# An expert layer after a graph product: the first layer's weights as stationary operand, pairs of tiles as moving operand

## The chip, the cores and the metric

One core of one Trainium2 chip. The metric is the device time of one execution in microseconds (us); times before are a median of three runs. All times of the profile count from the first instruction of the profiled execution.

## The reference, cut to what matters

12,500 rows of 256 values. Each row is normalised and multiplied by a sparse 256 x 256 matrix, whose entries come from the edges (src, dst) that lie within the first 256 nodes; the product is added to the row. Then an expert layer with 8 experts follows, of which each row takes two:

```python
D = 256; H = 512; E = 8; K = 2
logits = jnp.einsum('bsd,de->bse', xn, Wr) + br
top_vals, top_idx = jax.lax.top_k(logits, K)
w = jax.nn.softmax(top_vals, axis=-1)
for e in range(E):
    h = jax.nn.gelu(jnp.einsum('bsd,dh->bsh', xn, W1[e]) + b1[e], approximate=False)
    y_e = jnp.einsum('bsh,hd->bsd', h, W2[e]) + b2[e]
    y = y + y_e * w_full[..., e, None]
```

The result is x plus both terms. Products are made in three parts to keep precision: each factor is split into a high part (fp32r) and the rest, and high x high, high x low and low x high are added.

## The kernel before, in words

One core's five queues are written out by hand and meet at semaphores. The program has three stages.

**Start, to about 100 us.** SP loads src and dst as 125 rows of 1,700 numbers each (L343). VectorE makes a key of every edge (L776 to L780), TensorE turns the keys, and the few edges that count are picked; meanwhile the weights are loaded, split into high and low parts (w1h, w1l, w2h, w2l, resident for all eight experts) and b1 is joined with the normalisation's shift (b1row).

**Routing, to about 440 us.** 98 tiles of 128 rows in 14 groups of 7: normalise, multiply with the table, add, normalise again, route. GpSimd scatters every normalised row twice (L538) into `slots`, a DRAM buffer in which each expert's rows lie one behind the other; a row carries its number, its first expert and its weights (260 values). SP turns the x tiles over (L362 to L368: stores a finished one, loads the next but one).

**Expert stage.** The slots are worked through in 105 pairs of 128-row tiles; a pair has one expert, whose number is read from a table into a register. For each tile:

- SP loads 128 slot rows (`load_z`, L441), into one of four buffers.
- TensorE turns them (`turn_z`, L709: two transposes); ScalarE copies the high part out (`x_high`), VectorE the low part (`x_low`, L1122).
- `up` (L718): six products, x stationary, W1 moving with 512 columns, so that the tile's rows lie on the partitions. VectorE adds b1 (`h_bias`, L1134), ScalarE does the gelu (L1296).
- `turn_h` (L727): four transposes of the hidden tile, which the second layer needs with its columns on the partitions; ScalarE copies the high part, VectorE the low part (`h_low`, L1128).
- `down` (L736): twelve products, h stationary, W2 moving with 256 columns; VectorE adds b2 (`y_bias`, L1140), ScalarE multiplies by the weight (`y_scale`, L1309).
- GpSimd scatters the tile into `out` with addition (`scatter_add`, L556), by the row numbers that VectorE prepared (`meta`, L1113 to L1116).

The two rows of one node may stand in one pair's neighbours, so the scatters of a pair wait for those of the pair before:

```python
if b == 0:
    for c in range(2):
        wait_apart(pool, y_out[c], 32 * i + 16 * (u // 2), pool_passed)
```

The order on each engine is that of `tile_step`; on TensorE turn_z(u+3), up(u+2), turn_h(u+1), down(u); on VectorE x_low(u+3), h_bias(u+2), meta(u+1), h_low(u+1), y_bias(u). A loop round holds four tiles.

Of the kernel before, what the change touches and what calls it, by code (L numbers as in the profile page):

```python
# [23 lines left out]
ELAST = ECOLS - (EBLK - 1) * P  # L24
HALF = 2
# [24 lines left out]
ZB = 4  # L50
# [53 lines left out]
def build(nc, x, src, dst, edge_weight, gamma, beta, Wr, br, W1, b1, W2, b2, out):  # L104
    ctx = ExitStack()
    with ctx:
# [11 lines left out]
        w1h = sb("w1h", [P, E, KD, H], F32R)  # L118
        w1l = sb("w1l", [P, E, KD, H], F32R)
# [3 lines left out]
        XG = G * D  # L123
        arena_x = sb("arena_x", [P, 3 * XG], F32)
        arena_z = sb("arena_z", [P, 2 * G * ROW], F32)
        stage_more = sb("stage_more", [P, H], F32)
        xg = [arena_x[:, b * XG:(b + 1) * XG].rearrange("p (s d) -> p s d", s=G) for b in range(2)]
        xn = arena_x[:, 2 * XG:3 * XG].rearrange("p (s d) -> p s d", s=G)
        stage = [arena_z[:, i * H:(i + 1) * H] for i in range(3)] + [stage_more[:, :]]
        scaled = [arena_z[:, 3 * H:4 * H], arena_x[:, 2 * XG + 4 * D:2 * XG + 4 * D + H]]  # L130
        betb = arena_z[:, 4 * H:4 * H + KD * P].rearrange("p (k m) -> p k m", k=KD)

        table_id = arena_x[:, XG:XG + KD * D].rearrange("p (k d) -> p k d", k=KD)
        newer = arena_x[:, XG + KD * D:XG + 2 * KD * D].bitcast(I32).rearrange("p (k d) -> p k d", k=KD)
        hot_s = [arena_x[:, XG + (4 + i) * D:XG + (5 + i) * D] for i in range(2)]
        later = [arena_x[:, XG + 6 * D + i * P:XG + 6 * D + (i + 1) * P] for i in range(2)]
        hot_d = [arena_x[:, 2 * XG + 2 * i * D:2 * XG + 2 * (i + 1) * D].rearrange("p (a d) -> p a d", a=2) for i in range(2)]
        ECT = EBLK * EROWS
        place_raw = arena_z[0:EROWS, 0:ECOLS].bitcast(I32)
        diag_key = arena_z[:, 5 * H:5 * H + PICK * P].rearrange("p (j n) -> p j n", j=PICK)  # L140
        zg = [arena_z[:, b * G * ROW:(b + 1) * G * ROW].rearrange("p (s d) -> p s d", s=G) for b in range(2)]
        arena_s = sb("arena_s", [P, 2 * ECT], F32)
        score = arena_s[:, 0:ECT]
        junk = arena_s[:, ECT:2 * ECT]
        raw = [arena_x[0:EROWS, 0:ECOLS], arena_x[0:EROWS, ECOLS:2 * ECOLS]]
        key_raw = raw[0]
        diag_no = junk[:, 0:PICK * P].rearrange("p (j n) -> p j n", j=PICK)
        xT = [arena_s[:, 2 * i * D:2 * (i + 1) * D] for i in range(2)]
        zT = [arena_s[:, 4 * D:6 * D], stage_more[:, :]]
        x1g = arena_s[:, 6 * D:6 * D + XG].rearrange("p (s d) -> p s d", s=G)  # L150
        tile_row = arena_s[:, 0:TABLE]
        tmp_t = arena_s[:, TABLE:2 * TABLE]
        zin = [arena_s[:, 4 * D + i * ROW:4 * D + (i + 1) * ROW] for i in range(ZB)]
        EO = 4 * D + ZB * ROW
        ysb = [arena_s[:, EO + i * D:EO + (i + 1) * D] for i in range(ZB)]

        b1all = arena_x[:, 0:E * H].rearrange("p (e h) -> p e h", e=E)
        b2all = arena_z[:, 0:E * D].rearrange("p (e d) -> p e d", e=E)
        hact = [arena_z[:, E * D + i * H:E * D + (i + 1) * H] for i in range(2)]
        ysum = [arena_z[:, E * D + 2 * H + i * D:E * D + 2 * H + (i + 1) * D] for i in range(2)]  # L160

        table = sb("table", [P, KD, D], F32)
# [16 lines left out]
        b1row = sb("b1row", [E, H], F32)  # L179
# [61 lines left out]
        xh = [sb(f"xh{i}", [P, D], F32R) for i in range(2)]  # L241
        xl = [sb(f"xl{i}", [P, D], F32R) for i in range(2)]
        hh = [sb(f"hh{i}", [P, H], F32R) for i in range(2)]
        hl = sb("hl", [P, H], F32R)
        second = [sb(f"second{i}", [P, 1], F32) for i in range(ZB)]
        ywt = [sb(f"ywt{i}", [P, 1], F32) for i in range(ZB)]
        yid = [sb(f"yid{i}", [P, 1], U32) for i in range(ZB)]

# [73 lines left out]
        meta_ready = sem("meta_ready")  # L322
        h_mm = sem("h_mm")
        h_added = sem("h_added")
        h_ready = sem("h_ready")
        hT_mm = sem("hT_mm")
# [4 lines left out]
        y_ready = [sem(f"y_ready{i}") for i in range(2)]  # L331
# [9 lines left out]
        def _(sp):  # L341
            for i, a in enumerate((src, dst)):
                sp.dma_start(raw[i].bitcast(a.dtype), a.rearrange("(p c) -> p c", p=EROWS)).then_inc(raw_in, 16)  # L343
# [63 lines left out]
            with sp.Fori(0, GROUPS // 2 - 2) as i:  # L407
                for u in range(2):
                    turn_over(2 * i + u, u)
# [21 lines left out]
            sp.wait_ge(bias_out, 16)  # L431
            sp.dma_start(b1all, b1_dram.rearrange("(a e) h -> a e h", a=1).to_broadcast([P, E, H])).then_inc(b1_in, 16)
# [4 lines left out]
            def pair_row(i, u):  # L437
                return sp.value_load(tile_i[0:1, 1, bass.ds(2 * i + u // 2, 1)], min_val=0, max_val=SLOTS - PAIR)

            def load_z(r, u):  # L440
                sp.dma_start(zin[u % ZB][:, :], slots[bass.ds(r + P * (u % 2), P), :]).then_inc(z_in[u % ZB], 16)  # L441
# [3 lines left out]
            for u in range(0, ZB, 2):  # L445
                r = pair_row(0, u)
                load_z(r, u)
                load_z(r, u + 1)

            sp.dma_start(b2all, b2.rearrange("(a e) d -> a e d", a=1).to_broadcast([P, E, D])).then_inc(b2_in, 16)  # L450
            def next_z(i, many):
                for u in range(many):
                    if u % 2 == 0:
                        r = pair_row(i, u)
                    sp.wait_ge(zx_mm, ZB * i + u - 3)
                    sp.wait_ge(meta_ready, ZB * i + u - 3)
                    load_z(r, u)
            with sp.Fori(1, NT // ZB) as i:
                next_z(i, ZB)
            next_z(NT // ZB, NT % ZB)  # L460


        @block.gpsimd
        def _(pool):
# [82 lines left out]
            def scatter_add(i, u):  # L547
                b = u % 2
                wait_apart(pool, y_ready[b], 2 * i + u // 2 + 1, pool_passed)
                if b == 0:  # L550
                    for c in range(2):
                        if isinstance(i, int):
                            wait_from(pool, y_out[c], 32 * i + 16 * (u // 2))
                        else:
                            wait_apart(pool, y_out[c], 32 * i + 16 * (u // 2), pool_passed)
# [798 lines left out]
```

## Time and profile before

| | |
|---|---|
| median of three runs | 1201.21 us (1200.22 to 1204.14) |
| the profiled execution: time, span | 1200.61 us, 1198.8 us |
| TensorE busy, instructions | 1017.1 us (85%), 6336 |
| VectorE | 807.4 us (67%), 2833 |
| ScalarE | 621.6 us (52%), 1218 |
| GpSimd | 574.8 us (48%), 489 |
| chain that ended last | PE 70%, DVE 8%, POOL 7%, issue 6%, DMA 4%, ACT 2% |

PE is TensorE, PEld its loading of the stationary operand, DVE VectorE, ACT ScalarE, POOL GpSimd, SPq the issuing of DMAs by SP. Busy is the time within instructions; what an engine did in one stage is read from a stretch of that stage, not from these sums. The chain is followed back from the last instruction to whatever released each step. A GpSimd DMA instruction is busy while its pieces are written out; the transfer itself comes after.

### The profile page before, as it was taken

How to read it: one execution, taken by the hardware profiler on the slowest of the kernel's cores; microseconds unless marked ns; L12 is line 12 of the kernel's file. 1: busy time of each engine (PE TensorE's matmuls, PEld its weight loads, DVE VectorE, ACT ScalarE, POOL GpSimd, SP SyncE). 2: the span in 40 equal slices, each digit the busy share in tenths (PEclk: the TensorE clock that was granted, in tenths of full speed). 3: DMA queues.
4: the chain of work that ended last, by engine and by line, in shares of the span. 5: the costliest groups of instructions: out<-in, count | busy, mean ns of one | idle time of the engine just before them, and what ended most of it. 6: DMA issues, size and time to landing. Idle time of an engine off the chain costs nothing.

```text
span 1198.8 us, 26635 instructions
## 1 busy us (share of the span) xinstructions
PE 1017.1 (85%) x6336; PEld 882.8 (74%) x6337; DVE 807.4 (67%) x2833; ACT 621.6 (52%) x1218; POOL 574.8 (48%) x489
## 2 busy tenths in 40 slices
PE   1483977877977409999999999999999999999994
PEld 0122766766756408999999999999999999999994
DVE  2895767757765525777777777677777777777673
ACT  1344645535545204556555555555565555555552
POOL 2554176566466742444444444444444444444443
PEclk9697878768777658999999999999999999999998
DMA  2345364554543472444444444444444444444443
GB/s 70 89 133 171 88 199 161 190 167 157 176 159 120 145 242 57 76 76 78 75 75 79 75 75 79 75 75 79 75 74 80 72 77 77 74 76 78 75 75 40
DMA packets 107007, 123.32 MB, mean 103 GB/s; under 512 B 12734, under 2 KB 98150, under 8 KB 106728
## 3 DMA queue, kind: packets, MB, share of 16 engines
q0 software_dynamic: 39904, 53.56, 25.6%
q1 hardware_dynamic: 67080, 69.52, 20.8%
q8 instruction: 7, 0.11, 0.0%
q14 instruction: 16, 0.13, 0.0%
HBM read 54.02 MB, written 69.00 MB: 103 GB/s over the span
## 4 chain that ended last, share of the span: by engine, by line
PE 70%; DVE 8%; POOL 7%; issue 6%; DMA 4%; ACT 2%; SPq 1%; DVEq 0%; ACTq 0%; POOLq 0%
PE psum L718 24%; PE psum L736 24%; PE psum L727 7%; POOL slots L538 7%; PE psum L642 4%; PE psum L709 4%; PE psum L630 3%; PE psum L654 2%; DMA slots<-arena_z,pos 1%; DMA arena_x<-in_dst_dram 1%; DMA out_dram<-arena_s,yid 1%; ACT arena_x L1215 1%; DVE bn L836 1%; ACT arena_z L1219 0%; DVE alive L897 0%
## 5 line engine op out<-in xcount | busy, mean ns | idle before, releaser
L556 POOL DMA_INDIRECT out_dram<-arena_s,yid x210 | 328.5, 1564 | 426.2 <-DMA out_dram<-arena_s,yid 311.8
L736 PE MATMUL psum<-w2h,hh 128*128 x840 | 252.8, 301 | 1.7 <-DVE hl L1128 1.7
L538 POOL DMA_INDIRECT slots<-arena_z,pos x196 | 190.1, 970 | 131.4 <-DVE pos L1009 72.3
L736 PE MATMUL psum<-w2h,hl 128*128 x840 | 235.7, 281 | 0.0
L736 PE MATMUL psum<-w2l,hh 128*128 x840 | 235.1, 280 | 0.0
L1128 DVE TENSOR_TENSOR hl<-psum,hh 128x512 fp32r<-128x512 f32 x210 | 145.2, 691 | 128.6 <-PE psum L736 127.8
L718 PE MATMUL psum<-w1h,xh 128*128 x420 | 185.8, 442 | 2.0 <-DVE xl L1122 2.0
L1134 DVE TENSOR_TENSOR arena_z<-psum,arena_x 128x512 f32<-128x512 f32 x210 | 144.8, 690 | 58.0 <-PE psum L718 56.8
L1309 ACT ACTIVATE arena_s<-arena_z,ywt 128x256 f32<-128x256 f32 x210 | 107.4, 511 | 117.5 <-DVE arena_z L1140 112.8
L1177 ACT ACTIVATE hh<-psum 128x512 fp32r<-128x512 f32 x210 | 125.7, 599 | 79.3 <-PE psum L727 79.3
L718 PE MATMUL psum<-w1l,xh 128*128 x420 | 166.5, 396 | 0.0
L718 PE MATMUL psum<-w1h,xl 128*128 x420 | 166.4, 396 | 0.0
L736 PEld LDWEIGHTS psum<-w2l,hh 128*128 128x128 f32 x840 | 160.5, 191 | 0.0
L736 PEld LDWEIGHTS psum<-w2h,hh 128*128 128x128 f32 x840 | 158.2, 188 | 2.3 <-issue 1.2
L736 PEld LDWEIGHTS psum<-w2h,hl 128*128 128x128 f32 x840 | 157.5, 188 | 0.0
L1177 ACT ACTIVATE xh<-psum 128x256 fp32r<-128x256 f32 x210 | 80.8, 385 | 135.9 <-PE psum L709 135.8
L1296 ACT ACTIVATE arena_z<-arena_z 128x512 f32<-128x512 f32 x210 | 131.5, 626 | 7.2 <-DVE arena_z L1134 7.2
L642 PE MATMUL psum<-table,arena_s 128*128 128x256 f32 x392 | 126.2, 476 | 0.1
L727 PE MATMUL psum<-ident,arena_z 128*128 128x128 f32 x840 | 126.1, 273 | 0.0
L727 PEld LDWEIGHTS psum<-ident,arena_z 128*128 128x128 f32 x840 | 105.0, 141 | 28.6
L1122 DVE TENSOR_TENSOR xl<-psum,xh 128x256 fp32r<-128x256 f32 x210 | 87.4, 416 | 46.9 <-ACT xh L1177 28.7
L709 PE MATMUL psum<-ident,arena_s 128*128 128x128 f32 x420 | 80.9, 275 | 29.8 <-DMA arena_s<-slots 29.8
(184 smaller groups left out, 1530.5 us busy)
## 6 DMA issues: line engine op xcount, KB each, us to landing
arena_s<-slots SPq DMA_DIRECT2D x210, 130.0 KB, 2.1
arena_x<-in_x_dram SPq DMA_DIRECT2D x14, 512.0 KB, 5.3
out_dram<-arena_s SPq DMA_DIRECT2D x14, 512.0 KB, 3.5
arena_z<-in_L_ffn_W_dram SPq DMA_DIRECT2D x24, 256.0 KB, 3.0
arena_x<-in_x_dram SPq DMA_DIRECT2D x13, 384.0 KB, 4.5
out_dram<-arena_s SPq DMA_DIRECT2D x13, 384.0 KB
out_dram<-arena_s,yid POOLq DMA_INDIRECT x210, 3.8
slots<-arena_z,pos POOLq DMA_INDIRECT x196
```

What stands on the lines that cost most here:

```text
L538: pool.indirect_dma_start(slots[:, :], bass.IndirectOffsetOnAxis(ap=pos[b][0:n, k, s:s + 1], axis=0), zg[b][0:n, s, :], None).then_inc(sen ...
L556: pool.indirect_dma_start(out[:, :], bass.IndirectOffsetOnAxis(ap=yid[u][:, 0:1], axis=0), ysb[u][:, :], None, compute_op=ALU.add).then_in ...
L642: last = nc.tensor.matmul(bank[2 + q % 2][:, a * D:(a + 1) * D], xT[q % 2][:, a * D + k * P:a * D + (k + 1) * P], table[:, k, :], start=(k ...
L709: last = nc.tensor.transpose(bank[u % 2][:, k * P:(k + 1) * P], zin[u % ZB][:, k * P:(k + 1) * P], ident[:, :])
L718: last = nc.tensor.matmul(bank[2 + b], xs[b][:, k * P:(k + 1) * P], ws[:, bass.ds(e, 1), k, :].rearrange("p a h -> p (a h)"), start=(k == ...
L727: last = nc.tensor.transpose(bank[4 + b][:, k * P:(k + 1) * P], hact[b][:, k * P:(k + 1) * P], ident[:, :])
L736: last = nc.tensor.matmul(bank[6 + b][:, 0:D], hs[:, k * P:(k + 1) * P], ws[:, bass.ds(e, 1), k, :].rearrange("p a h -> p (a h)"), start=( ...
L1128: v.tensor_tensor(hl[:, :], bank[4 + b][:, :], hh[b][:, :].bitcast(F32), ALU.subtract).then_inc(hl_ready, 1)
L1134: v.tensor_tensor(hact[b], bank[2 + b], b1all[:, bass.ds(e, 1), :].rearrange("p a h -> p (a h)"), ALU.add).then_inc(h_added, 1)
L1177: return nc.scalar.activation(out_, in_, ACT.Copy)
L1296: nc.scalar.activation(hact[b], hact[b], ACT.Gelu).then_inc(h_ready, 1)
L1309: nc.scalar.activation(ysb[u % ZB][:, :], ysum[b], ACT.Copy, scale=ywt[u % ZB][:, :]).then_inc(y_ready[b], 1)
```

## The change

- **First layer.** `up` takes the block of W1 (128 x 128) as stationary operand and the x of a whole pair (256 rows) as moving one. The hidden layer comes out with its columns on the partitions, which is what `down` needs: `turn_h` is gone, and 24 products of 256 columns stand where 12 of 512 stood.
- **W1's copy.** The stationary operand is read at a fixed place, so VectorE copies the pair's W1 (2,048 numbers a partition, high and low) to one of two buffers `w1s` (`w_stage`).
- **b1** is now one number per partition and goes into the gelu as its bias (`gelu`, four pieces of 256 a pair, read from PSUM); `h_bias` and the broadcast of b1 to all partitions (`b1all`) are gone. b1 is loaded as columns (`b1T`), 4,096 pieces of 4 bytes, by SP after the first two turns of x.
- **Pairs.** All steps take a pair: one load of 256 slot rows (slots 2p and 2p+1 to partition p), one `x_high`, `x_low`, `y_bias` of 512 columns, and `meta` for both tiles at once. `h_low` takes both operands from SBUF, in two halves. A loop round holds four pairs. The scatters are as many as before, with the same wait for the pair before.
- **Buffers.** The front's arenas are released for the expert stage; row numbers and weights have four buffers, slot rows and results two (of pairs). `meta` of pair j waits for the scatters of pair j-4.
- **Edges.** src and dst are loaded in two parts, rows 0 to 111 and 112 to 124.

```diff
+EPARTS = ((0, 112), (112, EROWS))
...
+                rows = a.rearrange("(p c) -> p c", p=EROWS)
+                for lo, hi in EPARTS:
+                    sp.dma_start(raw[i].bitcast(a.dtype)[lo:hi, :], rows[lo:hi, :]).then_inc(raw_in, 16)
...
+            for u in range(2):
+                turn_over(u, u)
+            sp.wait_ge(bias_out, 16)
+                sp.dma_start(b1T[:, :], b1_dram.rearrange("e (k p) -> p (e k)", p=P)).then_inc(b1_in, 16)
+            with sp.Fori(1, GROUPS // 2 - 2) as i:
...
-            sp.dma_start(b1all, b1_dram.rearrange("(a e) h -> a e h", a=1).to_broadcast([P, E, H])).then_inc(b1_in, 16)
...
+            def up(i, u):
+                j, b = UN * i + u, u % 2
+                pe.wait_ge(w_staged, j + 1)
                 pe.wait_ge(xl_ready, j + 1)
+                for q in range(2):
+                    for m in range(2):
+                        hb = 2 * q + m
+                        for k in range(KD):
+                            for w, xs in ((0, xh), (1, xh), (0, xl)):
+                                last = nc.tensor.matmul(bank[2 + 2 * b + q][:, m * PAIR:(m + 1) * PAIR], w1s[b][:, w, k, hb * P:(hb + 1) * P],
+                                                        xs[b][:, k * PAIR:(k + 1) * PAIR], start=(k == 0 and w == 0 and xs is xh),
+                                                        stop=(k == KD - 1 and xs is xl))
+                    last.then_inc(h_mm, 1)
...
             def meta(i, u):
+                j, b, r = UN * i + u, u % ZB, u % MB
+                dve.wait_ge(z_in[b], 32 * i + 16 * (u // ZB) + 16)
+                for n in range(2):
+                    wait_from(dve, y_out[n], 16 * (j - 3))
...
+            def w_stage(i, u, e):
+                j, b = UN * i + u, u % 2
+                wait_from(dve, h_mm, 2 * (j - 1))
+                v.tensor_copy(w1s[b][:, :, :, :].rearrange("p w k h -> p (w k h)"), w1[:, bass.ds(e, 1), :, :, :].rearrange("p a w k h -> p (a w k h)")).then_inc(w_staged, 1)
...
+            def pair_step(i, u, es, left=UN):
                 if left > 2:
+                    x_low(i, u + 2)
+                    w_stage(i, u + 2, es[u + 2])
+                if left > 1:
+                    h_low(i, u + 1, 0)
+                if left > 2:
+                    meta(i, u + 2)
+                if left > 1:
+                    h_low(i, u + 1, 1)
+                y_bias(i, u, es[u])
...
             def scatter_add(i, u):
+                j = UN * i + u
+                for n in range(2):
+                    wait_apart(pool, y_ready, 2 * j + n + 1, pool_passed)
+                    if n == 0:
+                        for c in range(2):
+                            if isinstance(i, int):
+                                wait_from(pool, y_out[c], 16 * j)
+                            else:
+                                wait_apart(pool, y_out[c], 16 * j, pool_passed)
```

On TensorE, the first tile of a loop round before (ident marks a transpose, w1h and w1l the first layer, w2h and w2l the second; REGISTER_ALU and ISA rows set addresses and waits):

```order
L709 MATMUL psum<-ident,arena_s 128x128 x2
L714 REGISTER_ALU
L56 REGISTER_ALU
L718 ISA
L718 MATMUL psum<-w1h,xh 128x512
L718 REGISTER_ALU
L718 MATMUL psum<-w1l,xh 128x512
L718 MATMUL psum<-w1h,xl 128x512
...
L727 MATMUL psum<-ident,arena_z 128x128 x4
L56 REGISTER_ALU
L736 ISA
L736 MATMUL psum<-w2h,hh 128x256
```

and the first pair of a loop round now:

```order
L726 MATMUL psum<-ident,zin 128x128 x4
L731 REGISTER_ALU
L58 ISA
L739 MATMUL psum<-xh,w1s 128x256 x2
L739 MATMUL psum<-xl,w1s 128x256
...
L58 REGISTER_ALU
L750 ISA
L752 ISA
L752 MATMUL psum<-w2h,hh 128x256
```

The four transposes between the first and the second layer are gone, and the first layer's rows have the fixed buffer w1s and 256 columns.

On VectorE, one tile of a loop round before (xl is the input's low part, hl the hidden layer's, second and ywt the weights, yid the row numbers):

```order
L1122 TENSOR_TENSOR xl<-psum,xh 128x256
L1134 TENSOR_TENSOR arena_z<-psum,arena_x 128x512
L1113 TENSOR_SCALAR second<-arena_s,tile_e 128x1
L1115 CAST yid<-arena_s 128x1
L1116 SCALAR_TENSOR_TENSOR ywt<-second,arena_s 128x1
L1128 TENSOR_TENSOR hl<-psum,hh 128x512
L1140 TENSOR_TENSOR arena_z<-psum,arena_z 128x256
```

and one pair now:

```order
L1136 TENSOR_TENSOR xl<-psum,xh 128x512
L1141 ISA
L1141 COPY w1s<-w 128x2048
L1147 TENSOR_TENSOR hl<-hact,hh 128x512
L1127 SCALAR_TENSOR_TENSOR wadd<-zin,tile_e 128x2
L1129 CAST yid<-zin 128x2
L1131 TENSOR_TENSOR ywt<-wadd,zin 128x2
L1147 TENSOR_TENSOR hl<-hact,hh 128x512
L1153 ISA
L1153 TENSOR_TENSOR ysum<-psum,b2all 128x512
```

The addition of b1 (L1134) has gone, the copy of W1 stands right behind x_low, and the row numbers come between the two halves of h_low.

## Rows read from the trace of the kernel before

**Rows 1.** Busy time by stretch, in us (instructions), with clock, DMA share and GB/s.
```profile
700.00:800.00 100.00, 100.00 (x693) 90.76 (x692) 70.93 (x203) 59.07 (x116) 44.76 (x29) 1.00 0.47 76
```

**Rows 2.** Chain of waits in the expert stage: start, us, engine, output, line.
```profile
496.95 1.39 PE psum L718 x6
498.35 0.44 PE psum L727 x4
498.79 1.42 PE psum L736 x12
...
594.12 1.39 PE psum L718 x6
```

**Rows 3.** Timeline of GpSimd: start, length, what, in brackets idle before and releaser.
```profile
524.02 1.56 POOL L556 DMA_INDIRECT out_dram<-arena_s,yid  x1 [0.30 <-issue]
528.73 1.56 POOL L556 DMA_INDIRECT out_dram<-arena_s,yid  x1 [3.14 <-DMA out_dram<-arena_s,yid]
...
535.16 1.56 POOL L556 DMA_INDIRECT out_dram<-arena_s,yid  x1 [3.00 <-DMA out_dram<-arena_s,yid]
```

**Rows 4.** Groups by form, 600 to 1100 us: busy us, mean ns | idle before, releasers.
```profile
L556 POOL DMA_INDIRECT out_dram<-arena_s,yid x145 | 226.7, 1563 | 275.3 <-DMA out_dram<-arena_s,yid 214.1 <-issue 34.5 <-ACT arena_s L1309 26.7
...
L1296 ACT ACTIVATE arena_z<-arena_z 128x512 f32<-128x512 f32 x145 | 90.8, 626 | 3.2 <-DVE arena_z L1134 3.2
```

**Rows 5.** Two lines of VectorE (min/median/max ns, first and last start); its first operation (timeline).
```profile
L1102 DVE TENSOR_SCALAR arena_s<-iota_d,ends,jump x8: 330/332/397, 419.6 to 426.3; 128x112 f32<-128x112 f32 x8
...
L905 DVE TENSOR_SCALAR arena_x<-iota_d,pdf,number x8: 401/404/408, 58.3 to 84.8; 128x256 f32<-128x256 f32 x8
...
16.58 1.93 DVE L776 TENSOR_TENSOR arena_s<-arena_x 125x1700 f32<-125x1700 int32 x1 [16.46 <-DMA arena_x<-in_dst_dram]
```

**Rows 6.** Timeline of VectorE in the expert stage.
```profile
800.60 0.69 DVE L1134 TENSOR_TENSOR arena_z<-psum,arena_x 128x512 f32<-128x512 f32 x1 [0.52 <-PE psum L718]
801.20 0.20 DVE L1113 TENSOR_SCALAR second<-arena_s,tile_e 128x1 f32<-128x1 f32 x1
801.44 0.15 DVE L1115 CAST yid<-arena_s 128x1 uint32<-128x1 f32 x1
801.51 0.21 DVE L1116 SCALAR_TENSOR_TENSOR ywt<-second,arena_s 128x1 f32<-128x1 f32 x1
```

**Rows 7.** Timeline of the routing stage, two places; the line of its scatters (as rows 5).
```profile
218.87 0.97 POOL L538 DMA_INDIRECT slots<-arena_z,pos  x1 [0.30 <-issue]
...
219.38 0.17 DVE L1060 TENSOR_SCALAR var_u<-mv 128x7 f32<-128x7 f32 x1
...
243.86 0.97 POOL L538 DMA_INDIRECT slots<-arena_z,pos  x1 [0.30 <-issue]
...
244.39 0.41 DVE L998 COPY arena_z<-wtop 128x7 f32<-128x7 f32 x1
...
L538 POOL DMA_INDIRECT slots<-arena_z,pos x196: 926/971/1009, 145.0 to 435.2; - x196
```

**Rows 8.** While the edges load: busy time by stretch; loads (KB, median us to landing).
```profile
12.00:16.00 4.00, 0.00 (x0) 0.00 (x0) 0.00 (x0) 0.00 (x0) 0.00 (x0) 1.00 0.31 129
...
arena_x<-in_x_dram SPq DMA_DIRECT2D x14, 512.0 KB, 5.3
```

**Rows 9.** SP's DMA issues: at the start, and between the first turns of x.
```profile
2.03 0.88 SPq L346 DMA_DIRECT2D gam<-in_L_ffn_gamma_dram  x1
...
134.89 0.38 SPq L357 DMA_DIRECT2D arena_x<-in_x_dram  x1
...
145.68 0.39 SPq L366 DMA_DIRECT2D out_dram<-arena_s  x1
```

**Rows 10.** Before the first pair, and a long GpSimd wait: chain, DMA issues, timeline.
```profile
442.09 5.56 DMA arena_s<-slots
...
arena_x<-b_dram SPq DMA_DIRECT2D x1, 2048.0 KB, 9.1
...
570.62 1.56 POOL L556 DMA_INDIRECT out_dram<-arena_s,yid  x1 [3.86 <-issue]
```

More of the change, by code:

```diff
@@ L238, in build @@
         filler = sb("filler", [P, 2, ROW], F32)
[L241 to L247, printed above, removed]
+        ywt = [sb(f"ywt{i}", [P, 2], F32) for i in range(MB)]
@@ L406, in _ @@
             sp.dma_start(b1_dram, b1row[:, :]).then_inc(bias_out, 16)
[L407 removed]
+            for u in range(2):
+                turn_over(u, u)
+            sp.wait_ge(bias_out, 16)
+            with nc.allow_non_contiguous_dma(reason="a column for each expert and block"):
+                sp.dma_start(b1T[:, :], b1_dram.rearrange("e (k p) -> p (e k)", p=P)).then_inc(b1_in, 16)
+            with sp.Fori(1, GROUPS // 2 - 2) as i:
                 for u in range(2):
@@ L1165, in _ @@
-            with dve.Fori(1, NT // 4 - 1) as i:
+            for q in range(2):
+                h_low(0, 0, q)
+            for u in range(UN):
+                pair_step(0, u, es)
+            with dve.Fori(1, NPAIR // UN - 1) as i:
                 es = experts(nc, dve, tile_i[:, 0, :], i)
-                for u in range(4):
-                    tile_step(i, u, es)
-            es = experts(nc, dve, tile_i[:, 0, :], NT // 4 - 1)
+                for u in range(UN):
+                    pair_step(i, u, es)
@@ new lines, in x_high, with gelu @@
+                copy(xh[b][:, :], bank[b]).then_inc(xh_ready, 1)
+            def gelu(i, u, q, e):
+                j, b = UN * i + u, u % 2
+                act.wait_ge(h_mm, 2 * j + q + 1)
+                wait_from(act, hl_ready, 2 * (j - 2) + q + 1 if isinstance(i, int) else 2 * j + q - 3)
+                for m in range(2):
+                    hb = 2 * q + m
+                    ins = nc.scalar.activation(hact[b][:, hb * PAIR:(hb + 1) * PAIR], bank[2 + 2 * b + q][:, m * PAIR:(m + 1) * PAIR], ACT.Gelu,
+                                               bias=b1T[:, bass.ds(KH * e + hb, 1)])
+                ins.then_inc(h_ready, 1)
@@ L1314, in tile_step, with hidden, pair_step @@
+            def hidden(i, u, e):
+                for q in range(2):
+                    gelu(i, u, q, e)
+                    h_high(i, u, q)
+            def pair_step(i, u, es, left=UN):
+                if left > 2:
+                    x_high(i, u + 2)
                 if not (isinstance(i, int) and i == 0 and u == 0):
```

351 lines of the change are left out of this document (158 added, 193 removed).

## Prediction

> **What bounds the kernel now.** I read the busy time by stretch first: in the expert stage TensorE is busy 100.00 of 100 us at a granted clock of 1.00, VectorE 70.93, ScalarE 59.07 and GpSimd 44.76 [rows 1]. The chain of waits then says what a tile costs: six first-layer products 1.39 us, four transposes of the hidden tile 0.44, twelve second-layer products 1.42; between the two first-layer rows shown lie 28 tiles, 97.17 us, so 3.47 a tile and **6.94 a pair**; what is left, 0.22 a tile, is the two transposes of the input [rows 2]. There are 105 pairs.
>
> TensorE hides a second chain that is almost as long. GpSimd issues two scatters with addition for a pair and starts the next pair's only when both have landed. Where it runs undisturbed it is two issues of 1.56, 0.30 between them and 3.00 to 3.14 until the second has landed, **6.49 a pair** with the mean of the two; between the starts at 528.73 and 535.16 lie 6.43 [rows 3]. Over the stage the group of these issues waited 214.1 us for their own DMA and only 26.7 for ScalarE [rows 4]. This chain has 0.45 a pair to spare.
>
> **TensorE's part.** The hidden layer now comes out with its columns on the partitions, so the four transposes of each tile go: 2 x 0.44 = 0.88 a pair. The 12 first-layer products of 512 columns become 24 of 256. The second layer's products have just that form and twelve of them take 1.42, so 24 take 2.84 against 2 x 1.39 = 2.78 now: 0.06 more. TensorE would need 6.94 - 0.88 + 0.06 = **6.12 a pair**. As the scatters' 6.49 is more, that chain ends last: of the 0.82 at most 0.45 can be had.
>
> **VectorE and ScalarE.** VectorE gets a copy of 2,048 elements a pair. A single-source operation of 256 elements takes 0.404 and one of 112 0.332 [rows 5]: 0.5 ns an element, against 1.93 us for 1,700 elements of two sources [rows 5]. From 0.332 the copy is 0.332 + 1,936 x 0.0005 = 1.3; both rows carry two per-partition operands that a copy has not, so I take 1.2; at the rate of the two-source row it would be 2.3. A pair then holds four operations of 512 at 0.69 (0.60 from start to start), three small ones and the copy: some 4.5 us, at most 5.6, under 6.49 [rows 6]. ScalarE's four gelu pieces, even at the 0.626 of a whole one now, make 4.10 + 1.25 = 5.35 [rows 1, 4]. Neither ends last. The copy is early enough for its pair: it stands one step ahead of the first layer that reads it.
>
> **The new wait, and the collision.** The small operations that prepare the row numbers of pair u+2 wait, in VectorE's step u, until the scatters of pair u-2 have landed. GpSimd waits for the same event before it issues those of pair u-1. So where the scatters end last, VectorE and GpSimd start together, every pair. From that moment VectorE runs the three small operations (0.24 + 0.07 and a little: 0.35 [rows 6]), then h_low, y_bias and x_low at 0.60 each; queued behind them stands the copy: start 2.15, end 3.35. GpSimd issues its first scatter at about 0.2 (an estimate: the 0.30 of a gap without any wait is the most), its second at 0.2 + 1.56 + 0.30 = 2.06.
>
> The two share something. In the routing stage a small VectorE operation of SBUF to SBUF with one source takes 0.17 when it starts 0.51 into a GpSimd issue; one that starts 0.53 into another takes 0.41, and ends as the issue does [rows 7]. So an issue of 0.97 holds something from 0.53 of its length on. In an issue of 1.56 the same share gives 0.87; if the extra 0.59 lies wholly ahead, 1.12; wholly behind, 0.53. The second scatter then needs it at 2.06 + 0.87 = 2.93 (2.59 to 3.18), in the middle of the copy. If the copy holds it to its end, that issue ends 3.35 - 2.93 = **0.42 later** (0.17 to 0.76), and the pair takes 6.49 + 0.42 = **6.91**. That is my forecast for the stage: 105 x (6.91 - 6.94) = -3 us.
>
> The rows show only VectorE held by GpSimd. The other way round they show nothing: all 196 routing issues took 926 to 1009 ns, whatever short operation ran beside them [rows 7]. By these alone the pair takes 6.49.
> The Trainium skill (SBUF — State Buffer, section Who interferes with whom) says that the pair of ports is an exclusive lock held for the whole instruction, by whichever of a fast VectorE copy and a GpSimd operation comes first. By that rule the sum is the forecast's; without it, that of the first rival.
>
> **The rest.**
> - The edges. The two loads of 125 rows end at 16.5 us, with a DMA share of 0.31, five engines of sixteen, and 129 GB/s; 1.66 MB at that rate are 12.9 us. Spread over sixteen they are 4.0, and a load of 512 KB over 128 rows lands in 5.3 [rows 5, 8]. VectorE's first operation waits for nothing else by then, and the weights follow its end. I take 8.5 us off, between 0 (a small part as slow as the whole) and 10.
> - b1 as columns: 4,096 pieces of 4 bytes, issued by SP between two turns of the x tiles. A load of 256 such pieces takes SP 0.88, a plain one 0.39, so these some 8 us; SP stands idle from 135.28 to 145.68 there [rows 9]. What the pieces cost the loads behind them no row shows: 0 to 8, I take 2.
> - The broadcast of b1 (2,048 KB, 9.1 us) no longer stands ahead of the first slot rows, which took 5.56: -2, at most -3.5 [rows 10].
> - Some six GpSimd waits of the stage are about 0.8 longer, such as 3.86 [rows 10]. Now they are hidden; where the scatters end last they show: +4.
>
> Together -4.5 (from -13.5 to +12 at the far ends). **Sum: 1200.6 - 3 - 4.5 = 1193 us.** The profiled execution took 1200.61, and the median of the runs is 1201.21, so no correction is due. A difference of 0.3%, 3.6 us, is about what a measurement of this kernel can tell from none. Had TensorE's term alone counted, it would be 105 x 0.82 = 86 us less.
>
> **Rivals.**
> 1. *No collision*: the copy doesn't hold GpSimd up, or it runs at the slower rate and doesn't take the shared part at all. For it: no issue in this trace was ever stretched; against: VectorE is held, in every case that falls into the second half. Pair 6.49: 105 x -0.45 - 4.5 = -52, **1149 us**.
> 2. *Slower*: the issue needs the shared part early, since the added 0.59 lies behind that point, so the copy delays it by 0.76 or more (0.96 if GpSimd starts without the 0.2). Pair 7.25: 105 x 0.31 - 4.5 = +28, **1229 us**; 1250 at 0.96. It decides from a collision of 0.49 on, where 105 x (0.49 - 0.45) eats the 4.5. For it: at the head of each loop round VectorE loads eight expert numbers, which pushes the copy later in one pair of four; against: it puts all of the added 0.59 on one side, where a share of the length is the plainer guess.
> 3. *The change delivers*: scatters land sooner and TensorE stays the bound at 6.12: 105 x -0.82 - 8.5, **1106 us** (the +4 stays hidden then, and +2 and -2 cancel). Against it: the 3.0 of landing holds in every pair.
>
> **Chances.** Collision up to 0.5 (my forecast, 1166 to 1201): 0.38. Slower collision: 0.34. None: 0.25. TensorE the bound: 0.03. Faster by over 0.3%: 0.25 + 0.03 + 0.32 of the first case = 0.60; within: 0.07; slower: 0.33. As cases of both signs are likely, the range takes in rival 1 and the collision up to 0.8: 1143 to 1232; outside are rival 3 and the far ends of the others.
>
> **What would show it.** Right: GpSimd's issue of the second scatter at about 2.0 us where the first stays 1.56, a copy of 1.2 ending as it resumes, TensorE with 0.8 us of idle a pair behind the hidden layer's low part, and a chain of waits made of scatters and their DMA instead of products. Rival 1: both issues at 1.56, pairs 6.5 apart. Rival 2: the second issue at 2.3 or more. Wrong altogether: TensorE busy to 100% in the stage, or its granted clock no longer 1.00 there, since its 6.12 holds at that clock alone; or VectorE's first operation still near 16 us.

## The result, and the profile after

The changed kernel takes **1267.62 us** in the median of four runs (1261.34 to 1268.80) against 1201.70 for the kernel before in the same comparison: ratio **1.0536, 95% interval 1.0497 to 1.0575**. The forecast was 1193, its range 1143 to 1232: the sign was wrong. The profiled execution took 1267.70 us, 67.1 more than the one of before (1200.61).

Where the time came from is read first from the line of the scatters, whose first and last start bound the expert stage. The view of one line (min/median/max ns, first and last start), for the kernel before and then for the changed one:

```profile
L556 POOL DMA_INDIRECT out_dram<-arena_s,yid x210: 1561/1565/1637, 465.1 to 1189.2; - x105
```

```profile
L571 POOL DMA_INDIRECT out_dram<-ysb,yid x210: 1563/1889/2962, 461.7 to 1256.5; - x105
```

From the first issue of the first pair to the second issue of the last lie 104 pairs and one half (1.56 + 0.30): before (1189.2 - 465.1 - 1.87) / 104 = **6.94 us a pair**, after (1256.5 - 461.7 - 1.87) / 104 = **7.62**. That is +70.7 us for the stage; the first issue comes 3.4 us earlier, and the rest behind the last issue is 0.2 shorter. The sum is the 67.1. So the whole loss lies in the pair, and one number of the row tells why: the shortest issue is as short as ever, 1563 ns, but the median has gone from 1565 to 1889 and the longest from 1637 to 2962.

The busy time by stretch (us and instructions, then clock, DMA share, GB/s), of the stretch of [rows 1]:

```profile
700.00:800.00 100.00, 83.59 (x680) 80.38 (x679) 53.28 (x105) 53.87 (x118) 57.08 (x27) 1.00 0.44 69
```

TensorE fell from 100.00 to 83.59 at the same granted clock of 1.00. GpSimd rose from 44.76 to 57.08 although it issues fewer scatters in the stretch. The group of the scatters, 600 to 1100 us, as in [rows 4]:

```profile
L571 POOL DMA_INDIRECT out_dram<-ysb,yid x131 | 286.7, 2188 | 215.8 <-DMA out_dram<-ysb,yid 188.8 <-issue 22.1 <-ACT ysb L1332 4.9
```

A mean issue takes 2188 ns instead of 1563; its wait for ScalarE has gone from 26.7 us to 4.9. From the page of the changed kernel, its chain of waits by engine and two of its costliest groups:

```profile
DMA 33%; issue 19%; DVE 16%; PE 14%; POOL 6%; ACT 6%; DVEq 3%; SPq 1%; ACTq 1%; POOLq 0%
...
L752 PE MATMUL psum<-w2h,hh 128*128 x840 | 246.4, 293 | 122.7 <-DVE hl L1147 122.7
...
L1141 DVE CAST w1s<-w 128x2048 fp32r x105 | 127.9, 1218 | 0.8 <-DVE tile_i L1117 0.8
```

PE falls from 70% of the chain to 14, DMA rises from 4 to 33. TensorE waits 122.7 us, 1.17 a pair, for the low part of the hidden layer. W1's copy takes 1.218 us. The chain ends with the scatters, then; what makes them long is seen in the timeline of VectorE and GpSimd, in two pairs that follow one another:

```profile
804.30 0.22 DVE L1127 SCALAR_TENSOR_TENSOR wadd<-zin,tile_e 128x2 f32<-128x2 f32 x1 [2.94 <-DMA out_dram<-ysb,yid]
...
804.66 0.69 DVE L1147 TENSOR_TENSOR hl<-hact,hh 128x512 fp32r<-128x512 f32 x1
804.90 2.86 POOL L571 DMA_INDIRECT out_dram<-ysb,yid  x1 [3.00 <-DMA out_dram<-ysb,yid]
805.27 0.68 DVE L1153 TENSOR_TENSOR ysum<-psum,b2all 128x512 f32<-128x512 f32 x1
805.87 0.68 DVE L1136 TENSOR_TENSOR xl<-psum,xh 128x512 fp32r<-128x512 f32 x1
...
806.47 1.22 DVE L1141 CAST w1s<-w 128x2048 fp32r x1
...
808.07 1.57 POOL L571 DMA_INDIRECT out_dram<-ysb,yid  x1 [0.30 <-issue]
...
812.50 0.69 DVE L1147 TENSOR_TENSOR hl<-hact,hh 128x512 fp32r<-128x512 f32 x1
812.74 1.89 POOL L571 DMA_INDIRECT out_dram<-ysb,yid  x1 [3.10 <-DMA out_dram<-ysb,yid]
...
814.52 1.22 DVE L1141 CAST w1s<-w 128x2048 fp32r x1
...
814.93 2.24 POOL L571 DMA_INDIRECT out_dram<-ysb,yid  x1 [0.30 <-ACT ysb L1332]
```

VectorE and GpSimd do start together, released by the same landing. In the first pair the first issue ends at 807.76, 0.07 behind the copy (807.69). In the second pair the copy falls on the second issue, which ends at 817.17, 1.43 behind the copy (815.74). The first issue of that pair is longer too, 1.89, and ends 1.44 behind h_low (813.19). This suggests a rule: *an issue needs what VectorE holds almost from its start, about 1.56 - 1.43 = 0.13 us in, and takes 1.43 us more once it is let go; the holders are the copy, and h_low, which now reads both operands from SBUF.* y_bias and x_low, which read one operand from PSUM, lie beside the first issue as well.

The first pair shows a second place. Let go by h_low at 805.35, its issue would by the rule have ended at 806.79; the copy begins 0.32 before that, and the issue ends just behind the copy. In the second pair the copy begins 0.11 before the end of the first issue (814.52 and 814.63) and leaves that issue alone. Counted over this trace, the copy draws out the end of the first issue in 74 of the 105 pairs, as in the first pair shown, and holds the second issue from its start in 23, as in the second.

Two rows of the routing stage fit, where the first two copies (2.37 us together, from 428.58) fall beside scatters that take 0.97 otherwise:

```profile
428.37 1.55 POOL L552 DMA_INDIRECT slots<-arena_z,pos  x1 [0.30 <-issue]
428.58 2.37 DVE L1141 CAST w1s<-w 128x2048 fp32r x2 [0.81 <-DVE tile_i L1117]
...
430.23 1.56 POOL L552 DMA_INDIRECT slots<-arena_z,pos  x1 [0.30 <-issue]
```

The second ends at 431.79, 0.84 behind the copies (430.95), and 0.97 - 0.13 is 0.84.

### The profile page after: what moved, and what is told of

Same layout as the page of the kernel before. It is cut to its first block, busy times and chain, and to the rows that moved or that the text cites. A ratio compares the mean times of both kernels' runs of the same rounds, so it can differ in the third digit from the quotient of the medians.

```text
span 1265.9 us, 25353 instructions
## 1 busy us (share of the span) xinstructions
PE 966.0 (76%) x6756; PEld 876.5 (69%) x6757; DVE 725.3 (57%) x2203; ACT 627.7 (50%) x1324; POOL 697.2 (55%) x489
## 4 chain that ended last, share of the span: by engine, by line
DMA 33%; issue 19%; DVE 16%; PE 14%; POOL 6%; ACT 6%; DVEq 3%; SPq 1%; ACTq 1%; POOLq 0%
DMA out_dram<-ysb,yid 31%; POOL slots L552 6%; DVE ysum L1153 5%; PE psum L657 4%; ACT ysb L1332 4%; PE psum L645 3%; PE psum L669 2%; DVE wadd L1127 2%; PE psum L752 2%; PE psum L739 1%; DMA slots<-arena_z,pos 1%; ACT arena_x L1231 1%; DMA arena_x<-in_dst_dram 1%; DVE yid L1129 1%; DVE hl L1147 1%
## 5 line engine op out<-in xcount | busy, mean ns | idle before, releaser
L571 POOL DMA_INDIRECT out_dram<-ysb,yid x210 | 448.9, 2138 | 371.0 <-DMA out_dram<-ysb,yid 295.0
L752 PE MATMUL psum<-w2h,hh 128*128 x840 | 246.4, 293 | 122.7 <-DVE hl L1147 122.7
L739 PE MATMUL psum<-xh,w1s 128*128 128x256 f32 x1680 | 311.5, 286 | 0.0
L1332 ACT ACTIVATE ysb<-ysum,ywt 128x256 f32<-128x256 f32 x210 | 95.7, 503 | 330.0 <-DVE ysum L1153 325.2
L739 PEld LDWEIGHTS psum<-xh,w1s 128*128 128x128 f32 x1680 | 257.5, 189 | 0.1
L739 PE MATMUL psum<-xl,w1s 128*128 128x256 f32 x840 | 235.4, 280 | 0.0
L1147 DVE TENSOR_TENSOR hl<-hact,hh 128x512 fp32r<-128x512 f32 x210 | 145.4, 692 | 75.0 <-ACT hh L1193 75.0
L1315 ACT ACTIVATE hact<-psum,b1T 128x256 f32<-128x256 f32 x420 | 172.8, 461 | 3.8 <-PE psum L739 3.1
L739 PEld LDWEIGHTS psum<-xl,w1s 128*128 128x128 f32 x840 | 158.2, 188 | 0.0
L1193 ACT ACTIVATE hh<-hact 128x512 fp32r<-128x512 f32 x210 | 132.7, 632 | 6.7
L1141 DVE CAST w1s<-w 128x2048 fp32r x105 | 127.9, 1218 | 0.8 <-DVE tile_i L1117 0.8
```

The lines of the kernel that those rows point to most:

```text
L571: pool.indirect_dma_start(out[:, :], bass.IndirectOffsetOnAxis(ap=yid[u % MB][:, n:n + 1], axis=0), ysb[u % 2][:, n, :], None, compute_op= ...
L739: last = nc.tensor.matmul(bank[2 + 2 * b + q][:, m * PAIR:(m + 1) * PAIR], w1s[b][:, w, k, hb * P:(hb + 1) * P], xs[b][:, k * PAIR:(k + 1) ...
L752: last = nc.tensor.matmul(bank[6 + b][:, n * D:(n + 1) * D], hs[:, k * PAIR + n * P:k * PAIR + (n + 1) * P], ws[:, bass.ds(e, 1), k, :].re ...
L1141: v.tensor_copy(w1s[b][:, :, :, :].rearrange("p w k h -> p (w k h)"), w1[:, bass.ds(e, 1), :, :, :].rearrange("p a w k h -> p (a w k h)")) ...
L1147: v.tensor_tensor(hl[b][:, half], hact[b][:, half], hh[b][:, half].bitcast(F32), ALU.subtract).then_inc(hl_ready, 1)
L1193: return nc.scalar.activation(out_, in_, ACT.Copy)
```

## The experiments

The theory is the rule above. The main rivals: the scatter itself became dearer (new tiles, a landing of 4.4 us instead of 3.8 in 600 to 1100 us), or the place of the copy is indifferent. "A pair" is worked out below as above, from the first and last start of the scatters.

**Without the copy** (behind the first two pairs).

```diff
-                v.tensor_copy(w1s[b][:, :, :, :].rearrange("p w k h -> p (w k h)"), w1[:, bass.ds(e, 1), :, :, :].rearrange("p a w k h -> p (a w k h)")).then_inc(w_staged, 1)
+                if isinstance(i, int) and j < 2:
...
+                else:
+                    v.tensor_copy(w1s[b][:, 0, 0, 0:8], w1[:, bass.ds(e, 1), 0, 0, 0:8].rearrange("p a h -> p (a h)")).then_inc(w_staged, 1)
```

> This run leaves out the copy of W1 after the first two pairs (8 of 2,048 columns are copied, the rest of the buffers stays as it is), so the first layer multiplies by the wrong expert's weights. Collision theory: the scatter issues are long because VectorE's copy of 1.22 us, and a little the low part of the hidden layer (two SBUF inputs, 0.69 us), hold what the issue needs. Without the copy only the latter is left: the first issue of a pair 1.89, the second 1.56, a pair 6.49 + 0.33 = 6.82, the run 1267.7 - 105 x 0.81 = 1183 us. Rival A, the scatter itself is dearer (row numbers and rows now lie in tiles of two, the landing takes 4.4 instead of 3.8): issues and pair unchanged at 2.19 and 7.63, 1262 to 1268 us. Rival B, the start of GpSimd 0.6 behind VectorE costs, not the stretch: pair above 7.2, over 1225 us.

Measured 1176.17 us, ratio 0.9776 (0.9733 to 0.9820); a pair 6.79. The line of the scatters, and a pair in the timeline:

```profile
L571 POOL DMA_INDIRECT out_dram<-ysb,yid x210: 1562/1566/1992, 456.0 to 1163.9; - x105
...
803.60 0.69 DVE L1150 TENSOR_TENSOR hl<-hact,hh 128x512 fp32r<-128x512 f32 x1
803.75 1.98 POOL L571 DMA_INDIRECT out_dram<-ysb,yid  x1 [2.98 <-DMA out_dram<-ysb,yid]
...
806.04 1.56 POOL L571 DMA_INDIRECT out_dram<-ysb,yid  x1 [0.30 <-ACT ysb L1335]
```

The second issue is back at 1.56. The first is not: 1.98, ended 1.44 behind h_low. With the same tiles and the same scatters, 0.83 us a pair has gone with the copy, and the landing is back at a median of 3.9; so rival A falls; rival B would have kept the pair above 7.2.

**The hidden layer in PSUM.** The copy stays; h_low reads one operand from PSUM, and so does the copy of the high part; the first layer's next write to a bank waits for h_low instead of the gelu.

```diff
...
-                    ins = nc.scalar.activation(hact[b][:, hb * PAIR:(hb + 1) * PAIR], bank[2 + 2 * b + q][:, m * PAIR:(m + 1) * PAIR], ACT.Gelu,
+                    ins = nc.scalar.activation(bank[2 + 2 * b + q][:, m * PAIR:(m + 1) * PAIR], bank[2 + 2 * b + q][:, m * PAIR:(m + 1) * PAIR], ACT.Gelu,
...
-                v.tensor_tensor(hl[b][:, half], hact[b][:, half], hh[b][:, half].bitcast(F32), ALU.subtract).then_inc(hl_ready, 1)
+                v.tensor_tensor(hl[b][:, half], bank[2 + 2 * b + q], hh[b][:, half].bitcast(F32), ALU.subtract).then_inc(hl_ready, 1)
```

> The gelu writes back into its PSUM bank, so the subtraction that makes the low part reads one PSUM and one SBUF input; the copy stays. Theory with two holders: the first issue runs its 1.56 undisturbed (starts at 0.6, ends at 2.16), the second starts at 2.46, needs the shared part about 0.13 later, is held to the end of the copy at 3.37 and takes 1.43 more: 2.3 long; pair 6.49 + 0.78 = 7.27, 1267.7 - 105 x 0.36 = 1230 us. Theory with the copy as the only holder: the first issue stays as long as it is, 1265 us. A result under 1190 would say that the subtraction was the main holder.

Measured 1225.91 us, ratio 1.0202 (1.0159 to 1.0245); a pair 7.26. A pair in the timeline:

```profile
800.45 0.69 DVE L1147 TENSOR_TENSOR hl<-psum,hh 128x512 fp32r<-128x512 f32 x1
800.60 1.56 POOL L571 DMA_INDIRECT out_dram<-ysb,yid  x1 [3.06 <-DMA out_dram<-ysb,yid]
...
802.25 1.22 DVE L1141 CAST w1s<-w 128x2048 fp32r x1
802.47 2.43 POOL L571 DMA_INDIRECT out_dram<-ysb,yid  x1 [0.30 <-ACT ysb L1331]
```

The same subtraction of the same length, at the same place, no longer touches the first issue: 1.56. The second starts within the copy and ends 1.43 behind it. So h_low was the second holder, and it was one by its two SBUF operands.

**Both out.** The two edits above together.

> Both at once: gelu in PSUM, and the copy left out after the first two pairs (the first layer then uses the wrong expert's weights). Theory with two holders: every issue 1.56 to 1.60, pair 6.49 as the undisturbed chain of before, 1267.7 - 105 x 1.14 = 1148 us; the chain of waits is scatters and their DMA. If TensorE's 6.12 ended last the run would be near 1110. Copy the only holder: the same time as without the copy alone.

Measured 1147.08 us, ratio 0.9533 (0.9492 to 0.9573); a pair 6.49. The line of the scatters:

```profile
L571 POOL DMA_INDIRECT out_dram<-ysb,yid x210: 1561/1565/1637, 461.3 to 1138.5; - x105
```

It is the undisturbed chain of [rows 3], issues and all. The parts add up: the copy costs 7.26 - 6.49 = 0.77 a pair without the other holder and 7.62 - 6.79 = 0.83 with it, h_low 0.30 and 0.36.

**Half the copy** (the high half of W1; the low half is left out behind the first two pairs).

```diff
+                if isinstance(i, int) and j < 2:
...
+                else:
+                    v.tensor_copy(w1s[b][:, 0, :, :].rearrange("p k h -> p (k h)"), w1[:, bass.ds(e, 1), 0, :, :].rearrange("p a k h -> p (a k h)")).then_inc(w_staged, 1)
```

> This run copies, after the first two pairs, only the high half of an expert's W1 (1,024 columns) and leaves out the low half, so the first layer's small correction is the wrong expert's. Collision theory, with the issue holding out from 0.13 us on and taking 1.43 us more once the holder has ended: a copy of about 0.65, from 2.15 to 2.8, meets the end of the first issue (2.4) or the begin of the second; a pair about 0.4 longer than without the copy, 7.15 (6.95 to 7.35), 1217 us (1196 to 1238). Rival, what counts is that there is a copy, not its length: pair 7.6, 1265 us. Rival, a short copy slips between the two issues: 6.8, 1180 us.

Measured 1215.52 us, ratio 1.0077 (1.0047 to 1.0108); a pair 7.13. The half copy takes 0.69 us. A pair in the timeline, and one early issue:

```profile
804.84 0.69 DVE L1150 TENSOR_TENSOR hl<-hact,hh 128x512 fp32r<-128x512 f32 x1
805.09 2.33 POOL L571 DMA_INDIRECT out_dram<-ysb,yid  x1 [3.08 <-DMA out_dram<-ysb,yid]
...
806.65 0.69 DVE L1144 CAST w1s<-w 128x1024 fp32r x1
807.72 1.57 POOL L571 DMA_INDIRECT out_dram<-ysb,yid  x1 [0.30 <-issue]
```

```profile
491.62 0.69 DVE L1136 TENSOR_TENSOR xl<-psum,xh 128x512 fp32r<-128x512 f32 x1 [0.28 <-ACT xh L1196]
491.77 1.56 POOL L571 DMA_INDIRECT out_dram<-ysb,yid  x1 [0.30 <-issue]
492.23 0.68 DVE L1144 CAST w1s<-w 128x1024 fp32r x1
```

Delayed by h_low, the first issue is still open when the copy begins at 806.65, and ends 0.08 behind it. The copy begins 0.32 before the issue would have ended, so 0.24 of its length cost nothing, and with half the length more than half the cost is gone. The early issue shows more: a half copy that lies wholly in its middle, from 0.46 to 1.14 us in, leaves it at 1.56. In this trace that happens once. Full copy, half and none give 7.62, 7.13 and 6.79: the length of the copy counts, where it meets a start or an end.

**The copy later.** Everything is computed; the copy moves behind the first half of h_low, directly ahead of VectorE's wait.

```diff
                     x_low(i, u + 2)
-                    w_stage(i, u + 2, es[u + 2])
                 if left > 1:
                     h_low(i, u + 1, 0)
                 if left > 2:
+                    w_stage(i, u + 2, es[u + 2])
                     meta(i, u + 2)
```

> VectorE's copy stands behind the first half of the low part instead of ahead of it, so directly ahead of its wait for the scatters; nothing is left out. Collision theory: that half is ready at about 4.1 us after the release, the copy runs from 4.8 to 6.0, when both issues are over (first 1.89, second 1.56, ended at about 4.4): pair 6.82, 1183 us. If the half comes earlier than now, about 2.2, the copy runs from 2.9 to 4.1 and holds the second issue: pair 7.3 or more, 1230 us or more. Rival (the place of the copy is indifferent, the scatter itself is dearer): 1262 to 1268 us.

Measured 1176.58 us, ratio **0.9775** (0.9730 to 0.9821); a pair 6.78, the same as without the copy. The timeline, from the second issue of a pair to the first of the next:

```profile
800.01 1.56 POOL L571 DMA_INDIRECT out_dram<-ysb,yid  x1 [0.31 <-ACT ysb L1332]
...
801.93 1.22 DVE L1141 CAST w1s<-w 128x2048 fp32r x1
...
804.15 0.22 DVE L1127 SCALAR_TENSOR_TENSOR wadd<-zin,tile_e 128x2 f32<-128x2 f32 x1 [0.99 <-DMA out_dram<-ysb,yid]
...
804.51 0.69 DVE L1147 TENSOR_TENSOR hl<-hact,hh 128x512 fp32r<-128x512 f32 x1
804.66 1.98 POOL L571 DMA_INDIRECT out_dram<-ysb,yid  x1 [3.08 <-DMA out_dram<-ysb,yid]
```

The copy lies between the end of one issue (801.57) and the begin of the next, in time that VectorE had waited away. Moving one line turns 5% slower into 2% faster than before.

**Both mended.** The gelu in PSUM and the copy later, by the edits above; everything is computed.

> Nothing is left out: gelu back into PSUM, and the copy directly ahead of VectorE's wait for the scatters. Collision theory: the subtraction no longer holds the first issue, and the copy runs after the second issue has ended, so both issues take 1.56 and a pair 6.43 to 6.49, as with both taken out: 1142 to 1150 us, TensorE nearly full at 6.12 of 6.45. Rival: with the faster pair the copy starts earlier and meets the second issue again: that issue 2.3 or more, 1210 us or more.

Measured **1148.94 us, ratio 0.9547 (0.9522 to 0.9572)**; a pair 6.48. Its group of the scatters, 600 to 1100 us, and its busy time by stretch:

```profile
L571 POOL DMA_INDIRECT out_dram<-ysb,yid x156 | 244.0, 1564 | 259.5 <-DMA out_dram<-ysb,yid 224.9 <-ACT ysb L1331 23.3 <-issue 11.3
```

```profile
700.00:800.00 100.00, 98.75 (x809) 95.23 (x809) 63.43 (x124) 64.18 (x141) 47.77 (x31) 1.00 0.51 82
```

It beats both kernels, and two chains are now near their end together: the scatters at 6.48 a pair, and TensorE, busy 98.75.

**The copy on ScalarE** (behind its work on the hidden layer; h_low as in the changed kernel).

```diff
+            def w_stage(i, u, e):
+                j, b = UN * i + u, u % 2
+                wait_from(act, h_mm, 2 * (j - 1))
+                copy(w1s[b][:, :, :, :].rearrange("p w k h -> p (w k h)"), w1[:, bass.ds(e, 1), :, :, :].rearrange("p a w k h -> p (a w k h)")).then_inc(w_staged, 1)
...
                     hidden(i, u + 1, es[u + 1])
+                if left > 2:
+                    w_stage(i, u + 2, es[u + 2])
```

> The copy is made by ScalarE (behind its work on the hidden layer), VectorE makes none; the low part keeps its two SBUF inputs. Theory that only VectorE's instructions hold the issues: first issue 1.89, second 1.56, pair 6.75 and 1176 us, if ScalarE's 4.2 us of work a pair plus a copy of about 1.9 stay hidden in 6.75. Rival A, any engine's copy of these 8 KB a partition holds them: second issue 2.3 or longer, 1225 us or more. Rival B, ScalarE becomes late for the hidden layer: issues of 1.89 and 1.56, but GpSimd waits for ScalarE and a pair is 7 or longer, 1200 us or more.

Measured 1171.45 us, ratio 0.9740 (0.9716 to 0.9765); a pair 6.74.

```profile
800.12 0.69 DVE L1147 TENSOR_TENSOR hl<-hact,hh 128x512 fp32r<-128x512 f32 x1 [2.08 <-ACT hh L1190]
800.39 1.86 POOL L571 DMA_INDIRECT out_dram<-ysb,yid  x1 [3.02 <-DMA out_dram<-ysb,yid]
...
801.40 1.90 ACT L1190 ACTIVATE w1s<-w 128x2048 fp32r x1
801.53 0.69 DVE L1147 TENSOR_TENSOR hl<-hact,hh 128x512 fp32r<-128x512 f32 x1 [0.38 <-ACT hh L1190]
802.56 1.56 POOL L571 DMA_INDIRECT out_dram<-ysb,yid  x1 [0.30 <-issue]
```

ScalarE's copy of the same bytes lies across both issues and holds neither. The rows hold a second thing: the first issue is delayed by the h_low at its start (800.81 + 1.44 = 802.25), but not by the one beside its last 0.72 us (801.53 to 802.22). VectorE's copy did hold an issue near its end (806.47, above). h_low holds the issue only at its start, then; the copy holds it at its start and near its end.

**The same with the gelu in PSUM** (both edits are above).

> Nothing is left out: gelu back into PSUM and the copy on ScalarE. All issues 1.56; pair 6.43, 1143 to 1150 us, level with the later copy on VectorE, if ScalarE's 5.9 us a pair stay hidden in 6.43. Rival: ScalarE, 92% busy, becomes late for the scatters or the hidden layer: pair 6.6 or longer, 1165 us or more, with GpSimd waiting for ScalarE.

Measured 1156.54 us, ratio 0.9600 (0.9576 to 0.9624); a pair 6.59, all issues 1.56. Between the two forecasts. The added 0.11 a pair lies in the wait for the landing: the issues waited 313.3 us for their own DMA, against 297.6 with the later copy on VectorE, and the median landing in 600 to 1100 us is 4.1 instead of 3.8. Why the landing takes longer stays open.

**The edges.** The changed kernel with the edges in one part; the kernel before with the split alone (the lines of EPARTS in the change's diff); and the changed kernel once more.

```diff
-EPARTS = ((0, 112), (112, EROWS))
+EPARTS = ((0, EROWS),)
```

> The changed kernel with the edges in one part again, as before. Theory that the split's lead is lost on the way: VectorE's first operation 6.2 us later, the lead gone by the middle of the routing stage, because TensorE's granted clock rises to 1.00 later where it starts earlier; the first rows of an expert are loaded at the same time and the run is 1266 to 1269 us. Theory that the lead is kept: 6 us more, 1273 us.

> The kernel before with the split of the edges alone. Lead kept: 6 us less, 1195 us, the first load of slot rows at 436. Lead lost to the clock: 1200 to 1203 us, that load at 441 to 443, and the granted clock stays at 0.50 some 5 us longer at 170 to 180.

> The changed kernel once more, with the edges split, as a partner for the run with the edges in one part: against the kernel before 1.0562 there. Lead of the split kept (6 us): 1.051. Lead lost: 1.056. Between them, near 1.0536 as in its first measurement, means that about half of it is kept on average.

Measured: edges in one 1270.67 us, ratio 1.0562 (1.0535 to 1.0588); changed kernel again 1263.88, 1.0504 (1.0476 to 1.0531): the split is worth 0.0058 x 1203 = 7 us, give or take some 5 by the two intervals. In the kernel before, the split alone gives 1196.78, ratio 0.9936 (0.9906 to 0.9965): 7.7 us, interval 4.2 to 11.3. So the lead is kept on average, and my expectation that it is lost to the clock falls. It came from one pair of profiles. A single execution can lose it: in the seven runs with the split alone the time varies from 1186.05 to 1201.64, the profiled one is the slowest, and its first scatter into the output, 466.4, is no earlier than the 465.1 of the kernel before.

## Why the prediction was wrong

**The step that failed** is the place of the collision: "an issue of 0.97 holds something from 0.53 of its length on. In an issue of 1.56 the same share gives 0.87", from which followed "0.42 later (0.17 to 0.76)". (The same share of 1.56 is 0.85, not 0.87, which is 2 us of the sum.) From [rows 7] I had the point from which a running issue makes VectorE wait, and took it for the point from which VectorE can make the issue wait. The runs show two places, and neither is that point: the start of an issue, from about 0.13 us in, and its end. In 74 pairs the copy held the end of the first issue, which the forecast had free, and made it 0.97 us longer; in 23 it held the second from its start, 0.68 longer. (74 x 0.97 + 23 x 0.68) / 105 = 0.83 a pair, where the forecast had 0.42. The bounds for the point, 0.53 to 1.12, came from stretching one wrong reading and did not bound it.

The trace of before has no copy of such a length beside an issue, and one meeting with long two-operand instructions, at the first gather:

```profile
36.63 1.23 DVE L872 TENSOR_TENSOR arena_z<-ident,pkey 128x1024 f32<-128x1024 f32 x1
37.69 1.19 POOL L510 DMA_INDIRECT pw<-in_edge_weight_dram,wanted  x1 [9.53 <-DVE wanted L870]
37.78 1.22 DVE L873 TENSOR_TENSOR arena_s<-ident,number 128x1024 f32<-128x1024 f32 x1
```

That gather took 1.19 us, the other seven 0.95 to 0.97. So "no issue in this trace was ever stretched" was true of the scatters alone; whether VectorE lengthened the gather, or its being the first did, was not tried.

**A second holder was missing.** I let "the three small operations, then h_low, y_bias and x_low" run beside the first issue at no cost. h_low, whose operands the change moves from PSUM to SBUF, costs 0.30 to 0.36 a pair. The collision is 7.62 - 6.49 = **1.13 us a pair**, 0.42 in the forecast: 0.77 to 0.83 of it the copy, the rest h_low. 105 x (1.13 - 0.42) = 75 us, about the miss of 1267.6 - 1193.

**GpSimd's start** "about 0.2" behind VectorE was 0.5 to 0.6. By the rule it matters: an issue begun at 0.2 would have been past its 0.13 before h_low began, 0.36 behind the release (804.66 - 804.30). No run tests that.

**What held.** The kind of mechanism: a common release, then the copy on the scatters, and a chain of waits made of scatters and their DMA. Its place held in 23 pairs only, where the copy met the second issue. The undisturbed chain: 6.49, and 6.49 with both holders taken out. The copy: 1.2, measured 1.218. The first rival's 1149 us is what both holders out give (1147), and what the mended kernel gives (1149). The second rival, "the issue needs the shared part early", describes those 23 pairs, and the run with the hidden layer in PSUM. That its 0.76 to 0.96 also holds the copy's 0.83 in the changed kernel is luck, since 74 of the pairs went another way; its time of 1229 to 1250 lacks h_low.

**The small terms.** Edges: 8.5 forecast, 7 to 7.7 measured. (The two loads are 125 x 1,700 x 4 x 2 bytes, 1.70 MB and not 1.66, so 13.2 us at the rate of [rows 8].) b1 as columns, +2: some 0.4 at that place, as SP's two issues around it stand 142.47 - 131.32 = 11.15 us apart instead of 145.68 - 134.89 = 10.79 [rows 9]. The broadcast, -2, was not measured apart; from the first load of slot rows to the first scatter it is now 461.7 - 441.48 = 20.2 us instead of 465.1 - 442.09 = 23.0. The +4 for longer waits had no place beside the 6.49, which the run with both holders out took as a mean of all pairs. TensorE's need was put at 6.12; busy 83.59% of 7.62 is 6.37, so of the 0.82 only some 0.57 is there. That did not show, as the scatters' chain ended last.

The Trainium skill (SBUF — State Buffer, section Who interferes with whom) was weighed in the forecast with its exclusive lock. The traces agree that VectorE's copy, once it holds an issue, holds it until the copy ends. They differ where it says that whichever comes first holds the ports for its whole instruction: the copy at 806.47 starts 1.57 us into an issue, which by that would have held it, and still takes 1.22. I also drew the wrong sum from that rule: the forecast has the second issue at 2.06 and the copy at 2.15, so by it the issue would have kept the ports and the copy waited, and the sum is the first rival's 1149 us. The same section says that an instruction of VectorE with two SBUF inputs collides with a GpSimd instruction that reads SBUF; the traces agree for h_low, at the issue's start alone (0.30 to 0.36 a pair), but not for a shorter instruction shown in the last section. I had read past that sentence, though the change moves h_low's operands.

What was not tried: to part the common release, by more buffers for the row numbers; an issue with a holder at each point of its length; and two-operand instructions of several lengths at its start.

## What to carry to other kernels

Where GpSimd's DMA issues end last, look at what VectorE does beside them: here a copy of SBUF to SBUF held an issue that it met at its start or near its end, for as long as the copy ran, and a long instruction with two SBUF operands held the start; with one operand in PSUM, or with the copy on ScalarE, nothing was held. Place such a copy behind the issues, ahead of a wait that VectorE has anyway: that one line was worth 90 us here. And a change that takes work from the engine that ends last is worth no more than the distance to the next chain, so price what is added against that next chain, instruction by instruction, operands and memories included.

## What the runs showed of the hardware that was not expected

- An issue of GpSimd can be held from about 0.13 us after its start, and needs 1.43 us more when let go (0.84 for one of 0.97 beside the copy): behind the end of a holder that stood at their start, six issues in the rows above took 1.43 or 1.44.
- It can be held again near its end: a copy that began 0.32 us before it let the issue end 0.07 or 0.08 behind the copy (806.47; 806.65 with the half copy). One that began 0.11 before it (814.52) did not, nor did the half copy in the middle (492.23).
- The same subtraction of 128 x 512, 0.69 us, held the issue with both operands in SBUF and not with one in PSUM: first issue 1.89 to 1.98 against 1.56. Two SBUF operands are not enough in every case: in the kernel before, an addition of 128 x 112 over the first 0.3 us of a routing scatter left it at 0.97, where 0.84 behind its end would have made 1.15.

```profile
419.92 0.32 DVE L1103 TENSOR_TENSOR arena_s<-arena_s 128x112 f32<-128x112 f32 x1
419.93 0.97 POOL L538 DMA_INDIRECT slots<-arena_z,pos  x1 [0.30 <-issue]
```

- Executions differ in the routing stage by nearly as much as the split of the edges is worth. VectorE's first operation came at 9.8 to 10.6 us in all traces of the changed kernel and its variants with the split, yet the first scatter into the output started between 455.9 (copy on ScalarE) and 462.5 (half copy), and in two executions of the changed kernel itself at 461.7 and 457.8. TensorE's granted clock is one place where they part. After, then before, two stretches of the routing stage:

```profile
170.00:175.00 5.00, 5.00 (x22) 4.53 (x21) 3.09 (x14) 1.45 (x4) 3.78 (x4) 0.50 0.33 119
175.00:180.00 5.00, 3.83 (x17) 3.34 (x18) 4.28 (x35) 2.83 (x7) 1.94 (x2) 0.50 0.78 235
```

```profile
170.00:175.00 5.00, 5.00 (x21) 4.33 (x20) 2.08 (x9) 0.60 (x1) 3.78 (x5) 0.57 0.86 259
175.00:180.00 5.00, 3.61 (x28) 3.13 (x27) 4.18 (x29) 3.50 (x8) 3.78 (x5) 1.00 0.54 162
```

At 175 to 180 us TensorE runs at 2.4 GHz in the kernel before (1.00) and at 1.2 in the changed one (0.50), though the changed one is 3.2 us ahead just before (SP's issue at 142.47 against 145.68). That the clock makes the whole difference was not shown.
